# Regrouping projection blocks and row-maximum entries within the causal hosts of an attention pipeline

## The edit

In groups 0 to 2 of every causal host the projection halves 4a and 4a+1, so far one each in slots 0 and 1, are issued together in slot 1. Slot 0 keeps one row entry of two, slot 1 has two of one, on either side of the projection block. Group 3 and slot 2 stay as they were, and so does the full layer. The number of matmuls, row entries and reductions is the same.

```diff
-            ROW_PLACES = {3: ((2, 1, 2),) * 3 + ((1, 2, 2),), 4: ((2, 2, 2, 2),) * NG}
+            ROW_PLACES = {3: ((1, 2, 2),) * NG, 4: ((2, 2, 2, 2),) * NG}
...
             def halves_at(i, a, s):
                 if steps(i) == 3 and s == 2:
                     return [4 * a + 2, 4 * a + 3]
+                if steps(i) == 3 and a < NG - 1:
+                    return [4 * a, 4 * a + 1] if s == 1 else []
                 return [4 * a + s]
...
                         elif s == 0:
                             rows(i, a, s, 0)
-                            project(i, 4 * a, 0)
-                            project(i, 4 * a, 1)
+                            for half in halves_at(i, a, s):
+                                project(i, half, 0)
+                                project(i, half, 1)
                             values_before(i, a, s)
                             turn_rows(i, a, s)
+                        elif s == 1:
+                            rows(i, a, s, 0)
+                            for half in halves_at(i, a, s):
+                                project(i, half, 0)
+                                project(i, half, 1)
                             rows(i, a, s, 1)
-                        elif s == 1:
-                            if a == NG - 1:
-                                rows(i, a, s, 0)
-                            project(i, 4 * a + 1, 0)
-                            project(i, 4 * a + 1, 1)
-                            rows(i, a, s, 1 if a == NG - 1 else 0)
                             values_before(i, a, s)
```

## What the kernel has to compute

```python
Qf = jnp.concatenate([Q_std, q_tail], axis=-1)      # 16 heads of 16
Kf = jnp.concatenate([K_std, k_tail], axis=-1)
scores = jnp.einsum('bhtd,bhsd->bhts', Qf, Kf) * scale
scores = jnp.where(causal[None, None], scores, jnp.finfo(scores.dtype).min)
attn = jax.nn.softmax(scores, axis=-1)
out = jnp.einsum('bhts,bhsd->bhtd', attn, V)
y = out.transpose(0, 2, 1, 3).reshape(Bx, Tx, C)
return y @ Wp                                       # and x = x + 0.5 * y
```

## Where the time went without the edit

| | before |
|---|---|
| median of 3 runs (range) | 2053.93 us (2051.66 to 2054.9) |
| profiled execution, its own time | 2058.92 us |
| its span | 2056.9 us |
| TensorE matmuls (PE), busy | 1742.6 us (85%) |
| VectorE (DVE), busy | 1245.6 us (61%) |
| ScalarE (ACT), busy | 832.7 us (40%) |
| GpSimd (POOL), busy | 756.6 us (37%) |
| 1850 to 1900 us, in a causal layer: PE busy | 49.35 of 50 us, granted clock 1.00 |
| 1850 to 1900 us: DVE, ACT, POOL busy | 34.32, 24.86, 23.05 us |

### Profiler output for the unedited kernel

One profiled execution on the slowest core, in us unless ns is written; L12 is line 12 of the kernel. 1 busy time (PEld: TensorE's weight loads), 2 busy tenths in 40 slices (PEclk: granted clock), 3 DMA queues, 4 the chain that ended last, 5 costly groups with the idle time before them and its releaser, 6 DMA issues.

```text
span 2056.9 us, 34004 instructions
## 1 busy us (share of the span) xinstructions
PE 1742.6 (85%) x13352; PEld 872.2 (42%) x13352; DVE 1245.6 (61%) x2046; ACT 832.7 (40%) x842; POOL 756.6 (37%) x789
## 2 busy tenths in 40 slices
PE   5076799745836989999988999999999999999986
PEld 3065455424723444555533333333333355555442
DVE  5733688452336556666766777777776567776630
ACT  5022222241300344445533555555555544544442
POOL 4735163242322355444433221222311144444433
PEclk8589799867967889999999999999999999999985
DMA  9568020014865465556543344334533356666611
GB/s 380 187 176 198 0 29 13 0 53 146 232 81 73 60 93 85 78 87 89 89 73 54 64 73 74 59 60 70 76 70 59 63 85 95 100 98 98 96 44 42
DMA packets 154062, 185.21 MB, mean 90 GB/s; under 512 B 22769, under 2 KB 124593, under 8 KB 151857
## 3 DMA queue, kind: packets, MB, share of 16 engines
q1 hardware_dynamic: 141616, 166.13, 42.2%
q0 software_dynamic: 12288, 16.92, 4.3%
HBM read 67.05 MB, written 38.86 MB: 51 GB/s over the span
## 4 chain that ended last, share of the span: by engine, by line
PE 56%; DVE 5%; DMA 3%; POOL 3%; issue 2%; SPq 1%; DVEq 1%; ACT 1%; POOLq 0%
PE pb L1099 14%; PE pb L1138 12%; PE pb L1115 9%; PE pb L1153 8%; PE pb L1157 5%; PE pb L1163 4%; DVE wdec L1280 4%; PE pb L1121 2%; DMA work<-recips 2%; PE pb L1086 1%; DVEq L128 1%; SPq L1423 1%; POOL x_sb L671 1%; ACT work L1260 1%; POOL work L1405 1%
## 5 line engine op out<-in xcount | busy, mean ns | idle before, releaser
L1280 DVE TENSOR_REDUCE wdec<-pb 128x2 f32<-128x1024 f32 (+2 forms) x640 | 635.7, 1010 | 321.9 <-PE pb L1121 175.4
L1260 ACT ACTIVATE work<-pb 128x2048 f32<-128x2048 f32 x320 | 546.0, 1706 | 469.5 <-PE pb L1099 469.5
L1099 PE MATMUL pb<-arena 17*128 17x512 f32 (+3 forms) x3072 | 351.6, 543 | 4.4 <-ACT work L1260 3.9
L1138 PE MATMUL pb<-work 128*32 128x512 f32 (+3 forms) x3072 | 326.0, 513 | 11.1 <-POOL work L1405 10.8
L1115 PE MATMUL pb<-arena 64*128 64x512 bf16 (+3 forms) x1536 | 252.9, 338 | 66.1 <-DVE wdec L1280 51.3
L1405 POOL TENSOR_SCALAR_AFFINE_SELECT work<-work 128x512 f32<-128x512 f32 x256 | 163.1, 655 | 339.3 <-ACT work L1260 339.3
L1394 POOL TENSOR_TENSOR work<-work 128x512 bf16<-128x512 f32 x96 | 114.2, 1189 | 357.2 <-DVE work L1291 357.2
L1115 PEld LDWEIGHTS pb<-arena 64*128 64x128 bf16 x1536 | 75.1, 94 | 351.1 <-DVE wdec L1280 234.3
L1099 PEld LDWEIGHTS pb<-arena 17*128 17x128 f32 x3072 | 131.0, 190 | 132.5 <-issue 63.7
L671 POOL DMA_INDIRECT x_sb<-result_dram,slot_of x64 | 102.8, 1607 | 119.3 <-DMA result_dram<-work 102.1
L1121 PE MATMUL pb<-mask,ident 64*128 64x128 bf16 x2048 | 142.5, 222 | 0.0
(11 more groups left out here) (183 smaller groups left out, 2124.4 us busy)
## 6 DMA issues: line engine op xcount, KB each, us to landing
arena<-work SPq DMA_DIRECT2D x576, 128.0 KB, 4.7
work<-recips SPq DMA_DIRECT2D x96, 256.0 KB
work<-sorted_dram SPq DMA_DIRECT2D x64, 260.0 KB, 3.2
result_dram<-work SPq DMA_DIRECT2D x64, 256.0 KB, 2.6
sorted_dram<-work SPq DMA_DIRECT2D x1, 8320.0 KB, 27.5
arena<-in_ffn_masks SPq DMA_DIRECT2D x8, 1024.0 KB, 30.0
x_sb<-in_x_in SPq DMA_DIRECT2D x8, 512.0 KB, 8.4
out_x<-x_sb SPq DMA_DIRECT2D x8, 512.0 KB, 3.7
```

Of the source, the lines that this page charges most:

```text
L1099: last = pe.matmul(pb[:, h, at:at + T - q0], k4[rows, i % 2, a, c * P:(c + 1) * P], q4[rows, i % 2, a, q0:T], start=True, stop=True)
L1138: last = pe.matmul(pb[32 * h:32 * h + 32, 6, q0:T], v_aug[:, i % 2, c, a % 2, e, :], probs[:, n % 2, h, at:at + T - q0], start=s == 0, sto ...
L1260: act.activation(probs[:, n % 2, :, 0:w], pb[:, 0:G, 0:w], ACT.Exp, scale=HD ** -0.5).then_inc(exp_done, 1)
L1280: last = dve.tensor_reduce(row_cols[:, :, i2, 4 * g + tt], pb[:, 4:6, at:at + w], AX_X, ALU.max)
```

## On the chip

Run time went up by 2.0%.

| | before | after |
|---|---|---|
| median | 2052.8 us (4 runs, 2050.88 to 2054.9) | 2095.5 us (4 runs, 2087.59 to 2100.84) |
| ratio, 95% interval | | 1.0205 (1.0168 to 1.0241) |
| span of the profiled execution | 2056.9 us | 2095.7 us |
| PE busy in the span | 1742.6 us | 1750.5 us |
| one causal host, 3 to 6 and 16 to 20 (where the clock is 1.00) | 49.1 to 50.3 us | 51.0 to 51.7 us |

A forecast was written before the change was run, and what follows sets the result against it. It took TensorE to set the pace in causal hosts, with a new stall behind slot 0's scores. A loss of 0.4 to 0.75 us, say 0.58, over 3 groups of 16 hosts gave about +28 us: 2081 us, range 2066 to 2093.

The forecast's parts named there:

- That slot 0 can no longer cover its exponential: Slot 0 of causal groups: 2.20 us of work remains against about 3.15 us until the exponential ends; TensorE stands about 0.95 us.
- the way to a faster kernel that the prediction named: Slot 1 scores do not wait for the whole exponential; only merging counts, 48 times 0.2 us, about 2044 us; faster 0.08.
- That a group loses 0.4 to 0.75 us, 0.58 in the mean: Causal groups: slot 0 shrinks by 0.54 us, slot 1 grows by 0.43 and 0.86 us; net +0.75, nearer 0.4 in the next.
- the prediction's own terms, 0.75 less 0.28 us: Net +0.75 us a group; in the next group a 0.28 us slot 0 wait for VectorE vanishes inside the stall.
- That 16 hosts times three groups give the sum, as TensorE has no slack elsewhere, and that hosts without scores gain or lose next to nothing: All causal hosts: 0.4 to 0.75 us over 3 groups of 16 hosts, +19 to +36 us, about +28, all on the path.
- That this lower clock follows from the wait for the exponential: Experiments' theory, hosts at the stage ends: without the slot 0 stall the lower clock goes too, giving 2038 to 2050 us.
- That merging two projections saves about 0.2 us: Slot 1 projection block: one merged block takes 1.99 us, about 0.2 us less than two separate blocks.
- The rival that merging or the projection bank is at fault: Experiments' rival: the merged block costs, by the projection bank and its copies; 2080 us or more with the short exponential.

## Looking back

### Why the prediction was right in kind and too small

The prediction said: slower, by 28 us (2081, range 2066 to 2093). Measured was +42.7 us, 2095.5 us, ratio 1.0205. A host is the stretch of the program in which one of the 24 blocks has its scores, exponentials and values; a causal host has four groups of three slots, and a row entry is the pair of a few early score matmuls and the row maximum that VectorE takes from them.

- **That slot 0 can no longer cover its exponential: right.** The scores of slot 1 share PSUM banks with those of slot 0 and wait for their exponential. With a projection and a row entry gone, TensorE stood 0.88 us there in two groups of a host and 0.53 us in the other; forecast was 0.95 us. The slot took 3.13 us where 3.15 us were forecast. Over the whole program TensorE waited for these exponentials 43 times, 34.7 us in all, against 4 times and 3.9 us before; so the way to a faster kernel that the prediction named, that no stall appears, did not come. With the exponential of that slot cut to 1.02 us in the changed kernel, five causal hosts that had gone from 249.8 to 258.0 us took 249.4 us, and the same cut left the kernel before where it was (249.7 us). So in these hosts that wait was the whole loss.
- **That a group loses 0.4 to 0.75 us, 0.58 in the mean: right where the clock is full.** The three groups lost 0.74, 0.41 and 0.58 us. For the second the prediction's own terms, 0.75 less 0.28 us, give 0.47 us and not quite 0.4.
- **That 16 hosts times three groups give the sum, as TensorE has no slack elsewhere, and that hosts without scores gain or lose next to nothing: wrong, and this is the step that failed.** The durations came from a stretch with a granted clock of 1.00, and only nine of the sixteen causal hosts that compute scores run at it. In those nine the trace has 14.9 us, and changed alone they cost 12 us (ratio 1.0023 to 1.0074), where 0.58 us a group would make 15.7 us. The seven others, at the beginnings and ends of the causal layers, and the hosts without scores were forecast at some 12 us; the traces have 23.5 us there with the full host that follows them, and with only these hosts changed the kernel took 31 us more (ratio 1.0104 to 1.0177). The host ahead of the first scores, put at nothing, took 71.28 us after 66.88 us: with fewer projections between its row entries it waited 3.1 us longer for VectorE.
- **What the missing 15 us are.** In the hosts at the ends TensorE lost more of its clock to the lower of its two levels (lost clock is 1 minus the mean granted clock, times the length). With only them changed, the clock lost over the whole program was 214 us against 185 us in the kernel before beside it; with only the nine others changed it was 180 us. The Trainium skill, TensorE: Matmul & The Clock Gate, "What's actually happening", says that the throttled clock is the default and that activity releases it. The trace agrees as far as that goes: in one such host the clock fell to the lower level where TensorE was busy for only 5.44 of 8 us.
- **That this lower clock follows from the wait for the exponential: a later guess, and wrong.** With the short exponential the wait was gone, and yet 192 us of clock were lost against 174 us in the kernel before with the same exponential. Moving the row entry alone also lost 197 us, against 179 us. What in the order of these hosts turns the clock is not settled.
- **That merging two projections saves about 0.2 us: right, and it brought next to nothing.** A block of eight matmuls held TensorE for 1.92 us, two of four for 1.06 us each. The Trainium skill, TensorEngine Tiling (Array Packing), "Key Properties", says that a change of the tiling mode drains TensorE; the trace fits, as the merged block has one such change less, but no run here separates that from other reasons. Even with the stall taken away five hosts were only 0.3 us shorter than before (249.4 against 249.7 us), with 2.8 us of waits for the causal masking on GpSimd against 1.1 us.

So the measured loss of 42.7 us has two parts. About 23 us is the wait for the exponential of slot 0, over all sixteen causal hosts with scores, where the 28 us of the forecast stood: between the two kernels whose exponential was cut short the difference was only 19.3 us. The other some 19 us lie in the hosts at the ends of the causal layers, for which the prediction had nothing beyond that wait. Of these, the lower clock would be some 11 us, by an estimate: 18 us more of lost clock, at the 0.6 us of time that went with each us of it between the runs of one kernel. In the traces of the two kernels TensorE also waited 3 us longer for VectorE and 4 us longer for the masking on GpSimd.

The rival that merging or the projection bank is at fault is not needed for the nine hosts. Moving the row entry alone cost 21 us, but by another wait: two row entries with one projection between them left the reduction of 1.23 us uncovered by 0.27 us.

### What to carry to other kernels

On an engine that runs in order, each block is also the cover for somebody else's latency: before a block is moved, add up what remains between a producer and its next consumer, and compare it with that latency, for the slot that loses the block as for the one that gets it. Here a projection covered an exponential in one slot and a VectorE reduction in another: with both projections in slot 1 the kernel took 2095.5 us, with both in slot 0 2107.75 us. A price per repetition that is read at the full clock holds only for the repetitions that run at it; list the granted clock of every stretch before multiplying.

### What the runs showed of the hardware that was not expected

The spread between runs of one kernel goes with TensorE's clock: of the kernel before, one run took 2040.15 us at a mean clock of 0.920, and another 2060.99 us at 0.905. The changed kernel took 2087.59 us at 0.908 and 2100.84 us at 0.897. A change in the order of work at the ends of a layer moved this by as much as 29 us of lost clock, with the same number of matmuls, while in the full change the hosts in the middle stayed at 1.00 with 2.8 us of idle TensorE in each.
